# The denominators' sums moved to GpSimd, the layer norm's pass to ScalarE, and its statistics one step later, in a fused attention and mixture-of-experts kernel

**Profile.** The page is one execution under the profiler, slowest core; times in us unless marked ns, Lnnn a source line. Parts: engine busy times, 40 slices in busy tenths (PEclk is TensorE's granted clock), DMA queues, the critical chain, the costliest instruction groups (busy, mean ns, idle before and its releaser), DMA issues.

```text
span 2385.9 us, 57873 instructions
## 1 busy us (share of the span) xinstructions
PE 2251.9 (94%) x21300; PEld 1995.9 (84%) x21300; DVE 1714.2 (72%) x4311; ACT 1498.3 (63%) x4302; POOL 1440.9 (60%) x1821
## 2 busy tenths in 40 slices
PE   5999999999999999999999999979999999999999
PEld 5888788888888888878888888858989898989897
DVE  4788788887888878888888888875555555555553
ACT  2777777777777777777777777764444444444443
POOL 5456655665565665665566566527766666666663
PEclk8999999999999999999999999989999999999999
DMA  6455655655565655565565566456656565656561
GB/s 163 114 129 123 179 125 131 162 146 124 151 162 120 150 155 127 122 181 127 131 167 146 118 160 155 111 156 209 228 188 210 183 216 184 214 180 212 181 216 57
DMA packets 349915, 376.46 MB, mean 158 GB/s; under 512 B 169663, under 2 KB 235327, under 8 KB 347585
## 3 DMA queue, kind: packets, MB, share of 16 engines
q1 hardware_dynamic: 327616, 322.52, 50.1%
q0 software_dynamic: 22016, 50.24, 6.3%
HBM read 196.50 MB, written 88.23 MB: 119 GB/s over the span
## 4 chain that ended last, share of the span: by engine, by line
PE 57%; DVE 21%; SPq 8%; issue 6%; DMA 4%; ACT 2%; POOL 1%; DVEq 0%; POOLq 0%; ACTq 0%
DVE prob L915 10%; PE p_score L529 9%; PE p_turn L529 9%; PE p_proj L293 8%; PE p_proj L551 8%; SPq L1356 7%; PE p_turn L382 5%; PE p_att L551 4%; PE p_proj L303 4%; PE p_att L403 3%; PE p_score L368 3%; DVE den L937 2%; PE p_misc L502 2%; DVE xn L813 2%; DMA q_land<-stage 2%
## 5 line engine op out<-in xcount | busy, mean ns | idle before, releaser
L915 DVE CUSTOM_DVE_ANT_0 prob<-p_score,mask 128x384 f32<-128x384 f32 x768 | 576.0, 828 | 139.6 <-PE p_score L368 136.9
L648 ACT ACTIVATE prob<-prob,neg_max 128x384 f32<-128x384 f32 (+1 forms) x1024 | 595.1, 582 | 16.6
L382 PE MATMUL p_turn<-ident,prob 128*128 128x128 f32 x2816 | 433.3, 278 | 12.0 <-ACT prob L648 7.5
L293 PE MATMUL p_proj<-xt,wt 128*128 128x256 f32 x3072 | 393.3, 282 | 9.7 <-DVE xt L833 7.6
L368 PE MATMUL p_score<-ks,qn 96*128 96x384 f32 (+1 forms) x1024 | 342.4, 391 | 63.3 <-DVE row_max L915 55.4
L293 PEld LDWEIGHTS p_proj<-xt,wt 128*128 128x128 f32 x3072 | 383.8, 191 | 17.1 <-issue 17.1
L382 PEld LDWEIGHTS p_turn<-ident,prob 128*128 128x128 f32 x2816 | 331.5, 142 | 44.4 <-ACT prob L648 9.7
L662 ACT ACTIVATE probT<-p_turn 128x512 f32<-128x512 f32 x448 | 261.9, 585 | 139.3 <-PE p_turn L382 139.0
L1185 POOL CAST stage<-stage 128x256 fp32r<-128x256 f32 x256 | 101.6, 397 | 340.2 <-ACT stage L617 339.6
L368 PEld LDWEIGHTS p_score<-ks,qn 96*128 96x128 f32 x1024 | 170.0, 192 | 126.0 <-DVE row_max L915 114.1
L1198 POOL CAST qn<-q_land 96x1024 fp32r<-96x1024 f32 x128 | 257.4, 2019 | 0.0
(11 more groups left out here) (135 smaller groups left out, 4081.4 us busy)
## 6 DMA issues: line engine op xcount, KB each, us to landing
q_land<-stage SPq DMA_DIRECT2D x512, 64.0 KB, 2.0
ks<-stage SPq DMA_DIRECT2D x512, 64.0 KB
wraw<-in_L_ffn_w_gate SPq DMA_DIRECT2D x32, 1024.0 KB, 5.6
wraw<-in_L_ffn_w_up SPq DMA_DIRECT2D x32, 1024.0 KB, 6.7
wraw<-in_L_ffn_w_down SPq DMA_DIRECT2D x32, 1024.0 KB, 5.2
res<-in_L_attn_x SPq DMA_DIRECT2D x64, 256.0 KB, 3.3
sum_rows<-res SPq DMA_DIRECT2D x64, 256.0 KB, 3.0
xn_rows<-xn SPq DMA_DIRECT2D x64, 256.0 KB, 3.0
```

What stands on the lines that cost most here:

```text
L293: m = e.matmul(p_proj[:, r, 0:QT], wt[:, which, a, k, f * P:(f + 1) * P], xt[:, b, k, :], start=i == 0, stop=i == 3 * KT - 1)
L382: m = e.transpose(p_turn[:, n % 2, g * P:(g + 1) * P], prob[:, (s * QH + g) % SR, jj * P:(jj + 1) * P], ident[:])
L648: a = e.activation(prob[:, slot, 0:wd], prob[:, slot, 0:wd], ACT.Exp, bias=neg_max[:, par, T, g:g + 1], scale=SCALE, accum_out=row_sum[:, ...
L915: e.tensor_tensor_reduce(prob[:, slot, 0:CH * wd].rearrange("p (t c) -> p c t", c=CH), p_score[:, g % 2, 0:CH * wd].rearrange("p (c t) -> ...
```

**Timings so far.**

| what | value |
|---|---|
| median of 3 runs | 2386.78 us (2384.96 to 2390.41) |
| the profiled execution, its own time and its span | 2387.74 us, 2385.9 us |
| TensorE: matmul busy, weight loads busy | 94%, 84% |
| VectorE busy (whole span; in the group stage) | 72%; 7 to 8 tenths |
| ScalarE busy (whole span; in the group stage) | 63%; 7 tenths |
| GpSimd busy (whole span; in the group stage) | 60%; 5 to 6 tenths |
| mean granted TensorE clock | 0.984 |

**Reference program.**

```python
x = L0_attn_x                                   # (8, 1024, 512)
xn = _layernorm(x, axis=-1)                     # (x - m) / sqrt(v + 1e-5)

# attention: 16 heads of 32; scores outside the band are 0, not -inf
q = (xn @ Wq.T + bq).reshape(b, H, s, D)        # and k, v likewise
mask = (j >= i - 128) & (j < i + 128)
scores = jnp.where(mask, qk, 0.0) * scale
probs = jax.nn.softmax(scores, axis=-1)         # the far scores enter as exp(0)
out = probs @ v

# experts: 32 of them, top 1, capacity 320, tokens in order of arrival
gate, top1 = softmax(xn @ w_router), its argmax
g, u = buf @ w_gate, buf @ w_up
y = (silu(g) * u) @ w_down
x + attention + (xn + gate * y[slot])
```

**Patch.** The two small sums of the denominators (a product and an addition on 128x16) go from VectorE to GpSimd, just before the multiplication there; the reciprocal stays on VectorE and moves behind the addition of the far part, where it waits for GpSimd's sums. The normalized tile is written by ScalarE as one activation, scale times x plus shift, at the end of T=5 and 6 instead of T=4 and 5 on VectorE; GpSimd computes the shift (minus mean times scale) in two more small instructions after its twelve Newton instructions. The statistics go from T=2 to T=3, and GpSimd's Newton instructions from T=3 to T=4, where they stand behind the copy of the queries and the scattering of the slots.

```diff
--- before.py
+++ after.py
@@ -143,6 +143,7 @@
         rstd = sb1("rstd", [P, TPQ])
         veps = sb1("veps", [P, TPQ])
         newton = sb1("newton", [P, TPQ])
+        shift = sb1("shift", [P, TPQ])
         tri = sb1("tri", [P, P], BF16)
         ones_bf = sb1("ones_bf", [P, P], BF16)
         ex_iota = sb1("ex_iota", [P, NX])
@@ -218,8 +219,8 @@
         s_turned = [sem("s_turned_act"), sem("s_turned_dve")]
         s_pv, s_att = sem("s_pv"), sem("s_att")
         s_vsum, s_vsplit, s_vturn, s_frow = sem("s_vsum"), sem("s_vsplit"), sem("s_vturn"), sem("s_frow")
-        s_far, s_fare, s_den, s_fin, s_add, s_norm = (sem(n) for n in (
-            "s_far", "s_fare", "s_den", "s_fin", "s_add", "s_norm"))
+        s_far, s_fare, s_dsum, s_den, s_fin, s_add, s_norm = (sem(n) for n in (
+            "s_far", "s_fare", "s_dsum", "s_den", "s_fin", "s_add", "s_norm"))
         s_late = [sem(f"s_late{i}") for i in range(LR)]
         s_resdone = sem("s_resdone")
         s_store = [sem(f"s_store{i}") for i in range(NT)]
@@ -236,6 +237,7 @@
         s_hhi, s_hlo, s_down, s_y = sem("s_hhi"), sem("s_hlo"), sem("s_down"), sem("s_y")
 
         ROUTE = 18
+        NEWTON = 14
         R_LO, R_LOGIT, R_MAX, R_NTOP, R_IDX, R_TOPF, R_HOT, R_SEEN, R_POS, R_REJ, R_SLOTF, R_SLOT, R_GATE = (
             1, 2, 3, 5, 6, 8, 9, 11, 13, 15, 16, 17, 18)
         N_CONST = 25
@@ -606,6 +608,16 @@
                 e.activation(xt[:, 0, :, j * P:(j + 1) * P], p_proj[:, j, :].rearrange("p (k t) -> p k t", k=KT),
                              ACT.Copy).then_inc(s_xhi, 1)
 
+            def layer_norm(tt):
+                q, j = divmod(tt, TPQ)
+                w.wait_ge(s_newton, NEWTON * (q + 1))
+                if q:
+                    w.wait_ge(s_xturn, tt - TPQ + 1)
+                    w.wait_ge(s_xnst[j], 16 * q)
+                    w.wait_ge(s_resadd, tt - TPQ + 1)
+                e.activation(xn[:, j, :], res[:, tt % XR, :], ACT.Identity, bias=shift[:, j:j + 1],
+                             scale=rstd[:, j:j + 1]).then_inc(s_xn, 1)
+
             def stage_out(q, which, f):
                 half = f // 2
                 w.wait_ge(s_proj, 2 * KT * q + KT * which + f + 1)
@@ -692,6 +704,8 @@
                 if T == 0 and q > 0 or T == 4:
                     att_out(s - 1)
                 turned(s, 2)
+                if T in (5, 6) and q + 2 < NQ:
+                    layer_norm((q + 2) * TPQ + T - 5)
 
             def attention_done():
                 w.wait_ge(s_score, NS * QH)
@@ -744,6 +758,8 @@
                 w.wait_ge(s_down, NR * x_)
                 e.activation(hparts[:, 0, f, :], hid[:, n % 2], ACT.Copy).then_inc(s_hhi, 1)
 
+            for tt in range(TPQ):
+                layer_norm(tt)
             weights_hi(0)
             for tt in range(TPQ):
                 x_hi(tt)
@@ -753,6 +769,8 @@
             for f in range(KT):
                 stage_out(0, 1, f)
             weights_hi(2)
+            for tt in range(TPQ, 2 * TPQ):
+                layer_norm(tt)
             logits_out(0)
             for tt in range(TPQ, 2 * TPQ):
                 x_hi(tt)
@@ -790,28 +808,19 @@
                 j, r = tt % TPQ, tt % XR
                 w.wait_ge(s_x[r], 16 * (tt // XR + 1))
                 w.wait_ge(s_xn, tt - TPQ + 1)
+                w.wait_ge(s_newton, NEWTON * (tt // TPQ))
                 e.bn_stats(stats[:, j, :], res[:, r, :]).then_inc(s_stats, 1)
                 w.wait_ge(s_stats, tt + 1)
                 e.bn_aggr(moments[:, j, :], stats[:, j, :]).then_inc(s_mom, 1)
 
             def norm_scale(q):
                 w.wait_ge(s_mom, TPQ * (q + 1))
-                w.wait_ge(s_newton, 12 * q)
+                w.wait_ge(s_newton, NEWTON * q)
                 e.tensor_scalar(veps[:], moments[:, :, 1], 1e-5, None, ALU.add).then_inc(s_veps, 1)
                 w.wait_ge(s_veps, q + 1)
                 w.wait_ge(s_xn, TPQ * q)
                 e.tensor_scalar(rstd[:].bitcast(I32), veps[:].bitcast(I32), -0.5, float(0x5F3759DF), ALU.mult,
                                 ALU.add).then_inc(s_seed, 1)
-
-            def layer_norm(tt):
-                q, j = divmod(tt, TPQ)
-                w.wait_ge(s_newton, 12 * (q + 1))
-                if q:
-                    w.wait_ge(s_xturn, tt - TPQ + 1)
-                    w.wait_ge(s_xnst[j], 16 * q)
-                    w.wait_ge(s_resadd, tt - TPQ + 1)
-                e.tensor_scalar(xn[:, j, :], res[:, tt % XR, :], moments[:, j, 0:1], rstd[:, j:j + 1], ALU.subtract,
-                                ALU.mult).then_inc(s_xn, 1)
 
             def weights_lo(i):
                 for k in range(KT):
@@ -934,18 +943,18 @@
                 w.wait_ge(s_eout, s + 1)
                 w.wait_ge(s_norm, 4 * h)
                 e.tensor_tensor(cols(far_e[:]), cols(p_misc[:]), wide(eo), ALU.mult).then_inc(s_fare, 1)
-                e.tensor_tensor(tg(den[:, par, four, :]), tg(n_out[:, four, :]), eo, ALU.mult).then_inc(s_den, 1)
-                w.wait_ge(s_den, 3 * h + 1)
-                e.tensor_tensor(tg(den[:, par, four, :]), tg(den[:, par, four, :]), tg(row_sum[:, par, four, :]),
-                                ALU.add).then_inc(s_den, 1)
-                w.wait_ge(s_den, 3 * h + 2)
-                e.reciprocal(tg(rden[:, par, four, :]), tg(den[:, par, four, :])).then_inc(s_den, 1)
 
             def far_add(s):
                 h = s // 4
                 w.wait_ge(s_fin, h + 1)
                 w.wait_ge(s_fare, h + 1)
                 e.tensor_tensor(far_e[:], p_misc[:], far_e[:], ALU.add).then_inc(s_add, 1)
+                q, T = divmod(s, NT)
+                par, t0 = q % 2, (T // 4) * 4
+                four = slice(t0, t0 + 4)
+                w.wait_ge(s_dsum, 2 * h + 2)
+                w.wait_ge(s_norm, 4 * h)
+                e.reciprocal(tg(rden[:, par, four, :]), tg(den[:, par, four, :])).then_inc(s_den, 1)
 
             def step(s):
                 q, T = divmod(s, NT)
@@ -971,12 +980,10 @@
                 if T == 7 and q + 2 < NQ:
                     x_lo((q + 2) * TPQ + 1)
                 if q + 2 < NQ:
-                    if T == 2:
+                    if T == 3:
                         for tt in range((q + 2) * TPQ, (q + 3) * TPQ):
                             norm_stats(tt)
                         norm_scale(q + 2)
-                    if T in (4, 5):
-                        layer_norm((q + 2) * TPQ + T - 4)
                 if s < NS:
                     turned(s)
                 if T == 1 and q > 0 or T == 5:
@@ -1053,8 +1060,6 @@
             for tt in range(TPQ):
                 norm_stats(tt)
             norm_scale(0)
-            for tt in range(TPQ):
-                layer_norm(tt)
             weights_lo(0)
             for tt in range(TPQ):
                 x_lo(tt)
@@ -1064,8 +1069,6 @@
             for tt in range(TPQ, 2 * TPQ):
                 norm_stats(tt)
             norm_scale(1)
-            for tt in range(TPQ, 2 * TPQ):
-                layer_norm(tt)
             for t in range(TPQ):
                 v_add(0, t)
             for tt in range(TPQ, 2 * TPQ):
@@ -1152,7 +1155,7 @@
 
             def newton_steps(q):
                 w.wait_ge(s_seed, q + 1)
-                n = 12 * q
+                n = NEWTON * q
                 for _ in range(3):
                     w.wait_ge(s_newton, n)
                     e.tensor_tensor(newton[:], rstd[:], rstd[:], ALU.mult).then_inc(s_newton, 1)
@@ -1163,6 +1166,10 @@
                     w.wait_ge(s_newton, n + 3)
                     e.tensor_tensor(rstd[:], rstd[:], newton[:], ALU.mult).then_inc(s_newton, 1)
                     n += 4
+                w.wait_ge(s_newton, n)
+                e.tensor_scalar(newton[:], rstd[:], -1.0, 0.0, ALU.mult, ALU.add).then_inc(s_newton, 1)
+                w.wait_ge(s_newton, n + 1)
+                e.tensor_tensor(shift[:], moments[:, :, 0], newton[:], ALU.mult).then_inc(s_newton, 1)
 
             def residual(tt):
                 w.wait_ge(s_xn, tt + 1)
@@ -1197,12 +1204,24 @@
                 dst = qn[:].rearrange("p (g t) c -> p g t c", g=QH)
                 e.tensor_copy(dst[:, :, cut, :], src[:, :, cut, :]).then_inc(s_copy, 1)
 
+            def denominators(s):
+                q, T = divmod(s, NT)
+                h, par, t0 = s // 4, q % 2, (T // 4) * 4
+                four = slice(t0, t0 + 4)
+                eo = tg(e_out[:, par, four, :])
+                total = tg(den[:, par, four, :])
+                w.wait_ge(s_eout, s + 1)
+                w.wait_ge(s_den, h)
+                e.tensor_tensor(total, tg(n_out[:, four, :]), eo, ALU.mult).then_inc(s_dsum, 1)
+                w.wait_ge(s_dsum, 2 * h + 1)
+                e.tensor_tensor(total, total, tg(row_sum[:, par, four, :]), ALU.add).then_inc(s_dsum, 1)
+
             def normalize(s):
                 q, T = divmod(s, NT)
                 h, par, t0 = s // 4, q % 2, (T // 4) * 4
                 b, qd = divmod(q, QB)
                 w.wait_ge(s_add, h + 1)
```

(5 more changed lines are left out.)

**Outcome.** Change in run time: +1.2%.

The changed kernel takes 2416.86 us (median of 4 runs, 2413.07 to 2419.29) against 2386.39 us for the kernel before, which is 1.0124 times as long (95% interval 1.0104 to 1.0143), or 30 us slower.

What follows compares the result with a forecast made beforehand. VectorE and TensorE in turn were taken as the bound. About 0.5 us gained at T=1, a little work ahead, and GpSimd's delay netted 0.2 us per group, 6 to 7 us in all: 2380 us, range 2338 to 2410.

Steps and rivals of the forecast that it cites:

- VectorE and TensorE bound the groups in turn: Where the change acts, the chain of waits runs mostly through both; VectorE's masking sets when the next scores may start.
- the 95 to 140 us of the full sum: Gain over 30 groups if all 4.6 us removed from VectorE per group shortened the path; not expected.
- GpSimd's Newton instructions use up its 4 us of slack and make the reciprocal wait: Fourteen instructions (3.85 us) ahead of the sums, plus 0.55 us, use up GpSimd's 4.15 us wait for VectorE.
- this wait is the danger: GpSimd is the catch: VectorE's saving at T=4 and 5 becomes a wait for GpSimd, ahead of the next masking.
- The forecast end of the sums, 1018.85 us: GpSimd's denominator sums end at about 1018.59 - 4.15 + 4.4 = 1018.85 us; VectorE's reciprocal waits for them.
- the next step starts when it did or 0.5 us later: After VectorE's reciprocal waits for GpSimd's sums, the next masking step starts unchanged or 0.5 us later.
- 0.5 us remain at T=1: At T=1, where GpSimd is not late, a gain of about 0.5 us remains.
- The strongest way to the other side: Reciprocal ends 0.8 us later in each of 30 groups, nothing at T=1 helps: 2411 us; slower was given 0.34.
- Stretched by something that GpSimd does at the same time: Some normalized-tile and first-sum instructions on VectorE are lengthened; rows of 1152 ns and 907 ns for small work.
- ScalarE's pass, which the forecast took to cost little: Moving the normalized tile to ScalarE costs little, since ScalarE has idle time there; no size given.

**Why the prediction was wrong.**

The kernel became 30 us slower (1.0124, 1.0104 to 1.0143) where 2380 us and a small gain were forecast, with 2410 us as the upper bound. The main cause is the third part of the change, the later place of the statistics and of the Newton instructions. With both put back and the rest of the change kept, the kernel took 2366.5 us, 19 us less than before; the later places cost 50 us and turn a gain into a loss. About 27 of the 50 us come from the statistics, whose move the forecast did not price.

- *That VectorE and TensorE bound the groups in turn, and that the change takes work off VectorE* held. Between 200 and 1500 us VectorE was busy 997 us instead of 1094 us, and with the old places that was worth 19 us; the forecast rightly did not expect the 95 to 140 us of the full sum. The first sum's 0.91 us was the price of its place under GpSimd's copy: on VectorE, with the layer norm's pass on ScalarE, the statistics at T=2 and the Newton instructions at T=4, it took 0.17 us. That kernel took 2372.7 us, so most of the gain is there without the move of the sums; what that move is worth with the Newton instructions at T=3 was not run.
- *The step that failed is a term that the sum left out: the statistics' move from T=2 to T=3 was priced at nothing.* With the statistics alone put back, the kernel took 2389.3 us (1.0006 of before, inside the forecast range): this move costs 27 us. The 2 us of statistics push the placing of the tokens in T=4 into GpSimd's 2 us copy of the queries. Of its five small instructions (two additions for `seen`, then `rej`, `slot_f`, `slot_of`) the sum of the means was 1.14 us before and is 2.31 us after; the second pair of masks in that step starts 34.5 us into the group instead of 31.1. With only GpSimd's order altered, so that the copy comes behind the Newton instructions, these instructions took 1.08 us and the kernel 2398.7 us: 18 of the 27 us go with the copy over the placing and the scatter's wait that comes of it. What the other 9 us are stays open.
- *That GpSimd's Newton instructions use up its 4 us of slack and make the reciprocal wait* held as a wait: 46 us in 27 groups, 1.7 us each. *That this wait is the danger* held only in part. With the sums back on VectorE, and no wait, the kernel took 2415.3 us, the same as the changed one, and the chain that ends last hardly passes through GpSimd in either (1% and 3%): behind the late masks of T=4 the wait is no longer what ends last. With the statistics back at T=2 it is: there GpSimd holds 8% of the chain, the wait is 60 us in 26 groups, and taking it away, by the sums back on VectorE, moved the time from 2389.3 to 2372.7 us. The two delays overlap, so taking one away from the finished kernel shows nothing of it. (The forecast end of the sums, 1018.85 us, is 1018.84 us by its own terms, which changes nothing.)
- The estimate for that wait itself, "the next step starts when it did or 0.5 us later", is right for the length of the groups in the kernel without the statistics' move, 48.28 us against 48.37 before, but short for the step itself: its T=6 begins 0.98 us later in the group than before. The changed kernel's T=6 begins 1.95 us later.
- *That 0.5 us remain at T=1* is not borne out: what VectorE saves goes into a longer wait. VectorE reaches the router's logits earlier and waits 1.2 us for TensorE there instead of 0.4 us; with the sums back on VectorE and all else as changed it is 0.4 us again (11.5 us in 27 groups). The waits between 800 and 1220 us, before and after:

```profile
DVE logit_lo L845 <- PE p_misc L324: 3.3, 8, 0.4
```

```profile
DVE logit_lo L854 <- PE p_misc L326: 10.6, 9, 1.2
```

- *The strongest way to the other side* named the right direction and nearly the size, 2411 us, with the wrong reason, a reciprocal that ends 0.8 us late; that the number is near is luck.
- *"Stretched by something that GpSimd does at the same time"* was seen in the means and then used only for what the change removes, not for what it moves under the same copy. The Trainium skill, "SBUF — State Buffer", section "SBUF: two separate sides", says that VectorE and GpSimd share a pair of ports as an exclusive lock, which an instruction holds from its start to its end, for VectorE instructions with two SBUF inputs (against a GpSimd instruction that reads SBUF) or in a mode with two ports. The trace agrees: the addition of two SBUF operands that began 0.12 us into the copy took 1.95 us and ended with it, while the masks, which read PSUM and one SBUF tensor, are not stretched. In the changed kernel the ten of 128x384 that began under a copy took 0.80 to 0.84 us, where the median of the others is 0.83 us.

Left open: 8.8 us of the 31.7 us between the two profiled executions lie after the last mask, at the handover to the experts. Six kernels have ScalarE's pass, which the forecast took to cost little (the changed one and five of the variants), and all of them take 5 to 10 us longer there than the kernel before, also those that are faster in all. A kernel that differs from the one before only by the later statistics, Newton instructions and tiles, with the tiles still on VectorE, does not. TensorE waits 11.2 us instead of 4.8 us for the first expert's gathered rows. Nothing was tried on it.

The reading of ScalarE's pass as the cause falls: TensorE does wait for its tile (25 us of weight-load idle time between 200 and 1500 us), but as long in the kernel that is faster than before (27 us).

**What to carry to other kernels.**

A step that is moved without any change in its work still has a price: look at what the other engine does at the new time, and price every small VectorE instruction like those of the placing, which read SBUF, that lands under a long GpSimd instruction at up to the whole length of that one (here 0.17 us became 1.95 us), and at more where another GpSimd instruction follows at once. By the same look, an instruction that is long only under such a copy has little to give when it is moved off (here 0.91 us was 0.17 us of work). Judge a combined change part by part, since here a gain of 19 us and a loss of 50 us lay under one number. When two waits overlap, taking away one alone shows nothing; take them away one after the other, starting with the earlier one.

**What the runs showed of the hardware.**

A tile of 128x512 normalized on VectorE from SBUF took anything from 0.53 us to 4.65 us, by what GpSimd did meanwhile. One of the longest, in the kernel before with only the later statistics, Newton instructions and tiles (2451.0 us), began 0.84 us into one copy of the queries and ended 0.3 us after the next, with an addition between them. VectorE's and GpSimd's timelines there:

```profile
1058.06 4.62 DVE L813 TENSOR_SCALAR xn<-res,moments,rstd 128x512 f32<-128x512 f32 x1
```

```profile
1057.22 2.09 POOL L1198 CAST qn<-q_land 96x1024 fp32r<-96x1024 f32 x1
1059.28 1.27 POOL L1227 TENSOR_TENSOR ao<-ao,late 128x512 f32<-128x512 f32 x1
1060.49 1.90 POOL L1198 CAST qn<-q_land 96x1024 fp32r<-96x1024 f32 x1
```

So VectorE did not get its turn between these GpSimd instructions, which follow each other closely.

The reciprocal on 128x16, with one SBUF input, took 0.25 us in the mean in all runs, but in none did it begin under a copy of the queries, so whether a copy would stretch it is not shown. On ScalarE the layer norm's tile took 0.80 us from SBUF, as an activation with scale and shift; its plain copies of 128x512 from PSUM take 0.585 us.
